# Macaron block with an S4 layer: S4 sums, vectors and down B casts moved, kernel row from even and odd part

## What was changed

- The second set of S4 products and the S4 vectors move from behind tile 0's blocks to its first block.
- The S4 sums move from the end of tile 0 (two parts) and from behind tile 1's blocks (the third) into the turns 1, 5 and 6 of tile 1's blocks; the copy of the Cauchy sums stays at the end of tile 0.
- Of down B's three operations on VectorE, the cast of B and the scaling of the down scale go to ScalarE (block 8 of tile 0); the low part is left for block 10. The third weight sum is made whole in block 7 instead of by halves in 8 and 9.
- In tiles without a convolution group (0, 1 and 6) VectorE makes the third p sum of the next tile ahead of the second addition of the down product.
- The kernel row: the even part (257 columns) and the odd part (255 columns) are two accumulations; VectorE joins them to 512 values by a sum and a difference, the latter written backwards. ScalarE copies only the odd part. The row's scale is found one addition later.

```diff
--- before.py
+++ after.py
@@ -209,7 +209,10 @@
         omega, res = view(places[0], 0, P, 3, L // 2), view(ring, 3840, P, 2, L // 2)
         den, dsq = (view(places[1], at, P, 2, L // 2) for at in (0, L))
 
-        tab = view(ring, 0, P, 2, 2, L)
+
+        MID = L // 2
+        tab, tab_mid = view(ring, 0, P, 2, L), view(ring, 2 * L, 1, MID + 1)
+        k_odd = view(ring, 4096, 1, MID - 1)
 
         k_row, k_pad = view(ring, 4352, 1, L), view(ring, 5120, 1, 2, P + L, dt=F16)
 
...
@@ -459,11 +465,10 @@
                 if n == 0:
                     sp.wait_ge(s_dcast, M)
                     for k in range(2):
-                        for c in range(2):
-                            first = int(k == 0 and c == 1)
-                            sp.dma_start(tab[first:P, c, k, :], tab_d[c, k * P + first:(k + 1) * P, :])                                .then_inc(s_tab, 16)
-
-                    sp.dma_start(tab[0:1, 1, 0, :], tab_d[0, L // 2:L // 2 + 1, :]).then_inc(s_tab, 16)
+                        at = slice(k * P, (k + 1) * P)
+                        sp.dma_start(tab[:, k, 0:MID + 1], tab_d[0, at, 0:MID + 1]).then_inc(s_tab, 16)
+                        sp.dma_start(tab[:, k, MID + 1:], tab_d[1, at, 1:MID]).then_inc(s_tab, 16)
+                    sp.dma_start(tab_mid, tab_d[0, MID:MID + 1, 0:MID + 1]).then_inc(s_tab, 16)
                 if n == S4_TILE:
                     kernel_toeplitz()
                 if n > TILES:
@@ -764,6 +769,8 @@
                         z_high(n + 1, 0, 1)
                     if m in (6, 7):
                         z_high(n + 1, 0, m - 4)
+                    if m == 8:
+                        down_b_high()
                     if m in (9, 10):
                         z_high(n + 1, 1, m - 9)
 
@@ -821,7 +828,7 @@
                     p_high(n + 1, 0)
                 if s4:
                     act.wait_ge(s_row, 1)
-                    nc.scalar.activation(k_row, bank[3][0:1, :], ACT.Copy).then_inc(s_rcopy, 1)
+                    nc.scalar.activation(k_odd, bank[3][0:1, MID + 1:], ACT.Copy).then_inc(s_odd, 1)
                 pd_copy(n, 1)
                 if more:
                     p_high(n + 1, 1)
@@ -843,6 +850,13 @@
                 act.wait_ge(s_lr, 16)
                 nc.scalar.activation(a_w[:, :, 0:2 * R], a_raw, ACT.Copy, scale=A_SCALE).then_inc(s_ahi, 1)
                 nc.scalar.activation(a_raw, a_raw, ACT.Copy, scale=A_SCALE).then_inc(s_ahi, 1)
+
+            def down_b_high():
+
+                act.wait_ge(s_lrd, 48)
+                nc.scalar.activation(db_w[:, :], db_raw, ACT.Copy, scale=B_SCALE).then_inc(s_dbhi, 1)
+                nc.scalar.activation(d_scale[:, :], d_scale[:, :], ACT.Copy, scale=0.5 * Q_STEP / H_SCALE)\
+                    .then_inc(s_dscale, 1)
 
             def cast_up(c):
                 act.wait_ge(s_q[c], 32)
@@ -1050,6 +1064,8 @@
                     if m == 0:
                         s4_b_copy()
                         s4_products(0)
+                        s4_products(1)
+                        s4_vectors()
                     if m == 1:
                         dve.wait_ge(s_xrest[0], 16)
                     if m in (1, 2):
@@ -1067,12 +1083,11 @@
                     if m == 6:
                         down_a()
                     if m == 7:
-                        down_b()
-                    if m == 8:
 
                         dve.wait_ge(s_den, 1)
-                    if m in (8, 9):
-                        weight_sum(2, m - 8)
+                        weight_sum(2, 0, 1)
+                    if m == 10:
+                        down_b_low()
                     if m < M - 1:
                         h_low(n, m)
 
@@ -1087,6 +1102,8 @@
                         z_step(n + 1, m)
                     if m == 7 and n - 1 < TILES:
                         conv_stats(n - 1, 3)
+                    if n == S4_TILE and m in (1, 5, 6):
+                        s4_sums((1, 5, 6).index(m))
                     if m:
                         dve.wait_ge(f.lr_up, block(n, m - 1) + 1)
                         h_product(n, m - 1, up_sums(m - 1))
@@ -1098,10 +1115,8 @@
                 h_low(n, M - 1)
                 if n == 0:
                     s4_inverse()
-                    s4_products(1)
-                    s4_vectors()
+                    dve.wait_ge(s_dscale, 1)
                 if s4:
-                    s4_sums(2)
                     s4_roots(0)
                     s4_roots(1)
                     s4_fold()
@@ -1117,17 +1132,21 @@
                 if n < TILES:
                     conv_stats(n, 0)
                 if s4:
-                    s4_row_scale()
+                    s4_row_join()
                 if more:
                     p_sum(n + 1, 1)
                 if more:
                     p_split(n + 1, 1)
                 pd_split(n, 2)
+                if more and c is None:
+                    p_sum(n + 1, 2)
                 down_add(n, 1)
-                if more:
+                if more and c is not None:
                     p_sum(n + 1, 2)
                 if n < TILES:
                     conv_stats(n, 1)
+                if s4:
+                    s4_row_scale()
                 if c is not None:
                     conv_add(c * TS)
                     conv_add(c * TS + 1)
@@ -1155,8 +1174,7 @@
                 down_read(n, 3)
                 down_add(n, 3)
                 if n == 0:
-                    s4_sums(0)
-                    s4_sums(1)
+                    s4_cauchy_copy()
 
             def low_rank_b(part, g):
 
@@ -1173,12 +1191,10 @@
                 V.scalar_tensor_tensor(dw[:, :, H + R:H + 2 * R], da_raw, A_SCALE, dw[:, :, H:H + R],
                                        ALU.mult, ALU.subtract).then_inc(s_dw, 1)
 
-            def down_b():
+            def down_b_low():
 
                 last = slice(3 * R, 4 * R)
-                V.tensor_scalar(d_scale[:, :], d_scale[:, :], 0.5 * Q_STEP / H_SCALE, None, ALU.mult)
-                V.tensor_scalar(db_w[:, :], db_raw, B_SCALE, None, ALU.mult).then_inc(s_dhi, 1)
-                dve.wait_ge(s_dhi, 2)
+                dve.wait_ge(s_dbhi, 1)
                 V.scalar_tensor_tensor(db_w[last, :], db_raw[last, :], B_SCALE, db_w[last, :],
                                        ALU.mult, ALU.subtract).then_inc(s_dw, 1)
 
@@ -1239,14 +1255,15 @@
                 V.tensor_tensor(cw[:, o, :], cw[:, 12, :], cw[:, 13, :], ALU.subtract)
                 link(V.tensor_tensor(cw[:, o + 1, :], cw[:, 14, :], cw[:, 15, :], ALU.add))
 
+            def s4_cauchy_copy():
+                dve.wait_ge(s_cauchy, 1)
+                V.tensor_copy(cs[:, :, :].rearrange("p (h k) c -> p h k c", h=2),
+                              bank[7][:, 0:8 * KH].rearrange("p (k h c) -> p h k c", k=2, h=2)).then_inc(s_cread, 1)
+
             def s4_sums(part):
                 if part == 0:
                     dve.wait_ge(s_opk, 64)
                     V.tensor_scalar(opk[:, 1, 2:4], opk[:, 1, 2:4], -1.0, None, ALU.mult)
-                    dve.wait_ge(s_cauchy, 1)
-                    V.tensor_copy(cs[:, :, :].rearrange("p (h k) c -> p h k c", h=2),
-                                  bank[7][:, 0:8 * KH].rearrange("p (k h c) -> p h k c", k=2, h=2))\
-                        .then_inc(s_cread, 1)
                     dve.wait_ge(s_cread, 1)
                     product(0, cs[:, :, 1], cs[:, :, 5], cs[:, :, 2], cs[:, :, 6])
                 elif part == 1:
@@ -1283,9 +1300,17 @@
                 V.tensor_tensor(fold[:, 5, :], fold[:, 3, :], fold[:, 2, :], ALU.add).then_inc(s_fold, 1)
                 link(V.tensor_scalar(d_first[:, :], step_in[0:1, 1:2], 1.0 / Z_SCALE, None, ALU.mult))
 
+            def s4_row_join():
+
+                dve.wait_ge(s_odd, 1)
+                turned_row = bass.AP(k_row.tensor, k_row.offset + L - 1, [list(k_row.ap[0]), [-1, MID - 1]])
+                V.tensor_copy(k_row[:, 0:MID + 1], bank[3][0:1, 0:MID + 1])
+                V.tensor_tensor(turned_row, bank[3][0:1, 1:MID], k_odd, ALU.subtract).then_inc(s_rcopy, 1)
+                dve.wait_ge(s_rcopy, 1)
+                link(V.tensor_tensor(k_row[:, 1:MID], k_row[:, 1:MID], k_odd, ALU.add))
+
             def s4_row_scale():
 
-                dve.wait_ge(s_rcopy, 1)
                 link(V.tensor_tensor(k_row[:, 0:1], k_row[:, 0:1], d_first[:, :], ALU.add))
                 link(V.tensor_reduce(k_row_scale[:, 0:1], k_row, mybir.AxisListType.X, ALU.max,
                                      apply_absolute_value=True))
@@ -1624,10 +1649,13 @@
 
                 pe.wait_ge(s_fold, 1)
                 pe.wait_ge(s_tab, 80)
+                even, odd = bank[3][0:1, 0:MID + 1], bank[3][0:1, MID + 1:]
                 for k in range(2):
-                    for c in range(2):
-                        last = mm(bank[3][0:1, :], fold[:, 4 + c, k:k + 1], tab[:, c, k, :],
-                                  start=(k == 0 and c == 0), stop=(k == 1 and c == 1))
```

(10 more changed lines are left out.)

## The program it belongs to

```python
def reference(x, ...):                        # x: (2, 1024, 512) f32
    x = x + 0.5 * ffn(layernorm(x), ...)      # quantized, gated
    x = x + s4(layernorm(x), ...)
    x = x + 0.5 * ffn(layernorm(x), ...)
    return x

def qlinear(x, q, scale, A, B):               # q: int 0..15
    w = (q - 7.5) * (scale * 0.005)[:, None]
    return x @ w.T + 0.02 * (x @ A @ B)       # rank 32

def ffn(x, ...):                              # 512 -> 1376 -> 512
    h = silu(qlinear(x, gate...)) * qlinear(x, up...)
    return qlinear(h, down...)

def s4(u, Lambda, p, q, Vc, Ct, Bp, D, log_step):   # 64 states, L = 512
    B = Vc @ Bp
    Omega = exp(-2j * pi * arange(L) / L)
    g = 2 / exp(log_step) * (1 - Omega) / (1 + Omega)
    cauchy = lambda v: (v / (g[:, None] - Lambda)).sum(-1)
    k00, k01 = cauchy(conj(Ct) * B), cauchy(conj(Ct) * p)
    k10, k11 = cauchy(conj(q) * B), cauchy(conj(q) * p)
    K = ifft(2 / (1 + Omega) * (k00 - k01 * k10 / (1 + k11))).real
    return causal_convolution(u, K) + D * u   # along the last axis
```

## The kernel as it stood

| | before |
|---|---|
| median of 3 runs | 572.26 us (571.78 to 572.39) |
| the profiled execution | 572.44 us, its span 570.6 us |
| TensorE (PE) matmuls busy | 556.1 us, 97% |
| TensorE weight loads (PEld) | 447.9 us, 78% |
| VectorE (DVE) | 426.7 us, 75% |
| ScalarE (ACT) | 311.5 us, 55% |
| GpSimd (POOL) | 254.5 us, 45% |
| granted TensorE clock | full in all 40 slices of the span |

### Profiler output for the unedited kernel

The page is one execution under the profiler, slowest core; times in us unless marked ns, Lnnn a source line. Parts: engine busy times, 40 slices in busy tenths (PEclk is TensorE's granted clock), DMA queues, the critical chain, the costliest instruction groups (busy, mean ns, idle before and its releaser), DMA issues.

```text
span 570.6 us, 12647 instructions
## 1 busy us (share of the span) xinstructions
PE 556.1 (97%) x4814; PEld 447.9 (78%) x4814; DVE 426.7 (75%) x821; ACT 311.5 (55%) x771; POOL 254.5 (45%) x272
## 2 busy tenths in 40 slices
PE   7999989999999999999999999999999999999996
PEld 7644667897688877888778887788877888788975
DVE  5789988997789957899578884598845987555544
ACT  5777424774258831688217883178731776246611
POOL 4379511585026860368503784037830477014410
PEclk9999999999999999999999999999999999999999
DMA  8985532008040191001900029000382004440002
GB/s 265 333 298 187 84 60 71 10 1 130 15 20 6 21 174 25 6 2 29 180 16 2 1 38 170 15 3 1 63 146 66 24 2 52 88 157 2 2 0 75
DMA packets 90628, 40.56 MB, mean 71 GB/s; under 512 B 78953, under 2 KB 84073, under 8 KB 90569
## 3 DMA queue, kind: packets, MB, share of 16 engines
q1 hardware_dynamic: 89753, 39.62, 31.3%
q10 hardware_dynamic: 816, 0.14, 0.1%
HBM read 16.42 MB, written 4.19 MB: 36 GB/s over the span
## 4 chain that ended last, share of the span: by engine, by line
PE 81%; DVE 5%; issue 1%; ACT 1%; DVEq 0%; ACTq 0%
PE banks L1505 41%; PE banks L1424 26%; PE banks L1467 6%; PE banks L1640 5%; PE banks L1376 2%; PE banks L1444 1%; DVE ring L1029 1%; PE banks L1629 1%; DVE work L1017 1%; DVE X L1032 1%; DVE ring L965 0%; ACT p_stack L658 0%; DVE hT L994 0%; DVE w L1221 0%; DVE vt L1205 0%
## 5 line engine op out<-in xcount | busy, mean ns | idle before, releaser
L1505 PE MATMUL banks<-xT,w 128*128 128x256 f16 (+1 forms) x2156 | 260.2, 273 | 0.0
L1505 PEld LDWEIGHTS banks<-xT,w 128*128 128x128 f16 (+1 forms) x2156 | 212.4, 100 | 24.5 <-DVE work L988 1.0
L1424 PE MATMUL banks<-dw,hT 128*128 128x256 f16 (+3 forms) x1408 | 183.7, 286 | 0.0
L1424 PEld LDWEIGHTS banks<-dw,hT 128*128 128x128 f16 (+1 forms) x1408 | 135.2, 98 | 34.4 <-issue 0.9
L988 DVE SCALAR_TENSOR_TENSOR work<-banks,work 128x512 f32<-128x512 f32 (+1 forms) x88 | 60.6, 689 | 45.6 <-PE banks L1467 27.5
L493 POOL TENSOR_TENSOR rstd<-veps,minus_half 128x1 f32<-128x1 f32 x32 | 20.5, 645 | 164.5 <-DVE veps L894 164.4
L563 POOL TENSOR_SCALAR hT<-work 128x512 f16<-128x512 f32 x70 | 44.2, 631 | 98.6 <-DVE work L988 98.6
L566 POOL TENSOR_TENSOR hT<-work,hT 128x512 f16<-128x512 f32 x70 | 82.4, 1177 | 5.9
L1002 DVE SCALAR_TENSOR_TENSOR banks<-banks,scales,work 128x512 f32<-128x512 f32 (+1 forms) x77 | 57.7, 750 | 0.7 <-PE banks L1505 0.7
L1009 DVE SCALAR_TENSOR_TENSOR banks<-banks,scales,work 128x512 f32<-128x512 f32 (+1 forms) x77 | 57.8, 750 | 0.2 <-ACT work L796 0.2
L573 POOL TENSOR_TENSOR z<-zs,z 128x1024 f16<-128x1024 f32 (+1 forms) x28 | 55.0, 1974 | 6.1 <-ACT z L731 5.9
(11 more groups left out here) (181 smaller groups left out, 679.4 us busy)
## 6 DMA issues: line engine op xcount, KB each, us to landing
out_x<-X SPq DMA_DIRECT2D x16, 256.0 KB, 2.7
X<-in_x SPq DMA_DIRECT2D x1, 2048.0 KB, 9.9
ring<-in_gate_q_t SPq DMA_DIRECT2D x2, 768.0 KB, 9.6
hT<-in_up_q_t SPq DMA_DIRECT2D x2, 768.0 KB, 11.2
X<-in_b SPq DMA_DIRECT2D x2, 560.0 KB, 10.8
X<-in_x SPq DMA_DIRECT2D x4, 256.0 KB, 5.7
X<-in_x SPq DMA_DIRECT2D x1, 1024.0 KB, 13.0
ring<-in_down_q_t SPq DMA_DIRECT2D x1, 1024.0 KB, 13.6
```

Of the source, the lines that this page charges most:

```text
L1424: last = mm(acc(j)[:, 1 - c, 0:width], hT[0:rows[m], m, a, j * P:(j + 1) * P], dw[0:rows[m], m, src], start=(m == 0 and a == 0), stop=(m = ...
L1505: last = mm(dst[0:r, 0:HH], w[:, blocks + k, cols], xT[:, a, 2 * op + k, :], start=(first and k == 0 and a == 0), stop=(k == 1 and a == 1) ...
```

## A guess before measuring

TensorE was taken as the limit except where it waits for VectorE, so only those waits could pay. The terms 3.0 + 0.9 + 0 + 0.3 = 4.2 us gave 568.1 us, range 566.6 to 569.8.

## On the chip

The kernel needs nearly the same time, 0.3% less.

The changed kernel takes 571.05 us, the median of 16 runs (569.96 to 571.86), against 572.44 us before (16 runs, 571.78 to 573.55). The ratio is 0.997, with a 95% interval of 0.9964 to 0.9977: faster by 1.3 to 2.1 us, where 4.2 us were forecast. The profiled execution is the fastest of the sixteen: 569.96 us, its span 568.2 us.

A forecast was written before the change was run, and what follows sets the result against it.

The forecast's parts named there:

- Tile 0 would lose 3.0 us of its 3.2 us of waits: Tile 0: TensorE's four waits of 0.88, 1.04, 0.70 and 0.56 us would go, 3.0 us of 3.2 us taken as won.
- Tile 1's first low-rank matmul would not wait 1.26 us: Start of tile 1: the 1.26 us wait for VectorE, which ran the S4 sums first, would go; net 0.9 us.
- The sums between the blocks would give back 0.4 us: Tile 1's blocks: S4 sums between block operations, where VectorE idles by at most 0.4 us a block, cost 0.4 us.
- The forecast's way to a slower time: Sums delay VectorE in tile 1's full blocks (1.9 us), join (1.1) and row scaling (1.2) the last split: 573.5 us; slower 0.03.
- The shorter kernel row would bring nothing: Kernel row: falls from 3.59 to 2.2 us, but VectorE's join delays the last split, giving back 1.3 us; counted 0.
- The third p sum ahead of the addition would bring 0.3 us in the seventh tile: Seventh tile: making the third p sum before the addition would save about 0.3 us.

## Review

### Why the forecast's direction was right and its size wrong

The main cause: the third part of the S4 sums, moved into the seventh turn of tile 1's blocks, met an operation of GpSimd there, and its first small multiplication lasted 1.78 us instead of 0.15 us, until GpSimd's was through. TensorE lost 1.84 us in this block of the 4.0 us that it had won, and a single such multiplication in that turn, without the rest of the part, cost 1.15 us. With this part alone put back behind the blocks the kernel took 568.46 us, a ratio of 0.9928 (0.9915 to 0.9942) to before, where the whole change has 0.997 (0.9964 to 0.9977).

Point by point:

- *Tile 0 would lose 3.0 us of its 3.2 us of waits.* Three waits went (0.88, 1.04 and 0.56 us), as forecast. The fourth, of the third p product for a sum, was 0.70 us and stayed at 0.62 us: this sum still follows the addition and the statistics of the first group, which moved ahead together with TensorE's work. The lead, by which the same TensorE work starts earlier than before, grew by 2.55 us in tile 0 (0.30 us ahead at 25.36 us, 2.85 us at tile 1's first product, 90.76 against 87.91 us). This term was 0.45 us too large.
- *Tile 1's first low-rank matmul would not wait 1.26 us.* Right: it waits no longer, and the lead grew by 1.43 us up to it (97.21 against 92.93 us).
- *The sums between the blocks would give back 0.4 us, since VectorE idles by 0.4 us a block.* This is the step that failed, by 1.44 us: they gave back 1.84 us, all of it in the third part. The forecast set the sums against the idle time of VectorE alone; it did not ask what GpSimd does in the same turn. A single multiplication put into that turn lasted 1.78 us and cost TensorE 1.15 us; seven reductions with one input took 0.78 us in all and cost it 0.15 us. So not the amount of work counts, but the kind of operation beside GpSimd's. The forecast's way to a slower time did name 1.9 us lost in these blocks, but from VectorE pushed behind by too much work; that its size is close to the 1.84 us is luck. The Trainium skill, "SBUF — State Buffer", section "Who interferes with whom", states that a VectorE instruction with two SBUF inputs contends with a GpSimd instruction that reads SBUF, and section "Summary: rules for kernel authors" that the second to issue blocks until the first finishes. The traces of this turn agree: the multiplications end at 112.91 us in the changed kernel and at 113.20 us in the one with the single multiplication, GpSimd's operations at 112.89 and 113.17 us. Another place does not agree: in the kernel before, the part's first multiplication began behind tile 1's blocks 0.51 us into an operation of GpSimd that lasted 1.47 us, and took 0.15 us; there the measurement decides.
- *The shorter kernel row would bring nothing.* Right. The row fell by 1.09 us (3.52 to 2.43 us in the profile's chains of work, where 1.3 us were reckoned), but VectorE sets the end of that stage, and TensorE waits 1.56 us for its last split. With the row as before that wait was 0.31 us, and from tile 1's second block to tile 2 it took 63.82 us against 63.98 us.
- *The third p sum ahead of the addition would bring 0.3 us in the seventh tile.* Right: the lead, 2.15 us at tile 2, was 2.06 us at the seventh tile's start (441.06 against 439.00 us) and 2.46 us at its end. No run took this move by itself.

With the third part behind the blocks the whole came close to the forecast after all (568.46 us, 4.1 us below the kernel before, where 4.2 us were forecast), but by misses that cancel: in its trace tile 0 gave 2.57 us instead of 3.0 us, the way into tile 1 and its blocks 1.44 us instead of 0.9 us. That is luck.

The warning was in the trace of before, where S4 products that the change moves away ran beside the same kind of GpSimd operation. The timeline of VectorE and GpSimd before, at the end of tile 0 and, in the last two lines, behind tile 1's blocks:

```profile
68.32 3.78 POOL L573 TENSOR_TENSOR z<-zs,z 128x1024 f16<-128x1024 f32 x2 [5.92 <-ACT z L731]
...
70.43 1.69 DVE L1205 TENSOR_SCALAR vt<-rr,state 128x2 f32<-128x2 f32 x1
72.06 0.72 POOL L540 TENSOR_TENSOR ring<-w 128x256 f32<-128x256 f32 x1
72.16 0.64 DVE L1206 SCALAR_TENSOR_TENSOR wv<-rr,state,vt 128x2 f32<-128x2 f32 x1
...
136.04 1.47 POOL L547 TENSOR_TENSOR c_rstd<-c_veps,minus_half 128x4 f32<-128x4 f32 x1
136.55 0.15 DVE L1235 TENSOR_TENSOR cw<-opk,cs 128x4 f32<-128x4 f32 x1
```

Two columns took 1.69 us and ended at 72.12 us, with GpSimd's operation (72.10 us); the next took 0.64 us and ended with GpSimd's next (72.80 and 72.78 us). The same two operations for the first set of products, at 26.91 and 27.17 us with GpSimd idle, took 0.22 us each. The forecast counted the long ones as work that moves, not as a sign of what a move can meet.

The last two lines set a limit: the third part's first multiplication, in its old place, lasted 0.15 us, though GpSimd's operation on four columns had begun before it and went on beyond it. So not every GpSimd operation holds VectorE up; which do, beyond those above, was not tested.

What stays open: the steps sum to 2.2 us (2.55 + 1.43 - 1.84 - 0.29 + 0.31, the 0.29 us lost from tile 1's eighth block through its down product), while the medians differ by 1.4 us and the ratio allows up to 2.1 us. The traced execution was the fastest of sixteen, and the others have no trace. In five traces of kernels with the changed tile 0, the time from the first wait for ScalarE to tile 1's first product is 62.53 to 63.42 us (65.10 us before), so tile 0 gave 2.6 us in three of them and 2.1 and 1.7 us in the others. The last is the kernel with the old row, where TensorE waits 0.52 us for ScalarE in a block. Whether this differs from execution to execution or comes with the edit is not shown. For the same reason the 2.6 us between the medians of the changed kernel and of the one with the third part put back are only in part explained, by the 1.84 us of the seventh block. And no run took GpSimd's operation out of that turn: that it holds the multiplication back rests on the two ending together, and on the same multiplication taking 0.15 us one block earlier, where GpSimd was idle.

### What to carry to other kernels

Before small operations of VectorE are moved into its idle time, read what GpSimd runs in the same turn: here VectorE's idle 0.4 us lay beside a 2.1 us operation of GpSimd, and one multiplication of four columns cost TensorE 1.15 us. Such a stall isn't shown as idle time but as the length of a small operation, so compare an operation with its likes, and its end with the other engine's ends. And work taken from the bounding engine pays only where that engine sets the end of the stage: the shorter row saved TensorE 1.1 us, and it waited 1.25 us longer for VectorE.

### What the hardware showed

- VectorE's multiplication of two 128x4 operands in SBUF lasted 1.78 us in three traces, until GpSimd's operation on 128x1024 ended (within 0.03 us); its likes took 0.15 us. Reductions with one 128x4 input took 0.78 us for seven beside the same operation, and a product with one operand in PSUM its usual 0.69 us.
- Beside a GpSimd operation on 128x4 that lasted 1.47 us, the same multiplication took 0.15 us.
- One input is no guarantee: the scaling of 128x2 by a value for each partition lasted 1.69 us beside GpSimd in the kernel before, and 0.22 us where GpSimd was idle. Which other forms wait was not tried.
